# K's second part by a subtraction on VectorE, and context statistics dealt over the steps of self-attention

### Which function is being tuned?

```python
# layer 0
q = _ln(x, sa_ln_g, sa_ln_b)
x = x + _mha(q, q, sa_in_w, sa_in_b, sa_out_w, sa_out_b)        # self-attention, 16 heads of 8
qc = _ln(x, ca_q_ln_g, ca_q_ln_b)
kv = _ln(ctx, ca_kv_ln_g, ca_kv_ln_b)                           # 8 x 1500 x 128
x = x + _mha(qc, kv, ca_in_w, ca_in_b, ca_out_w, ca_out_b)      # cross-attention
x = _fuse_moe(x, ...)                                           # 8 experts, the best 2 per token
# layer 1
xn = layer_norm(x, ln_gamma, ln_beta)
q = xn @ bit_quant(Wq).T + bq
k = ctx @ bit_quant(Wk).T + bk
v = ctx @ bit_quant(Wv).T + bv
x = x + (softmax(q k^T * SCALE) v) @ bit_quant(Wo).T + bo
```

### Which lines change?

K's second part becomes `kf - first part`, rounded to bf16, on VectorE; it was a copy of GpSimd's `kr` to bf16. It now waits for ScalarE alone; GpSimd's third part waits for both. At the start, unit 0's statistics are split: six chunks ahead of the steps, the others after the first step. Units 1 and 2 get theirs in steps 2 to 4 and in step 10. Unit 1's context is normalised by VectorE instead of GpSimd. The memsets of `vaug` move ahead of the steps, and K's second parts for unit 1 out of the maxima tiles to the place behind the query split. The mean of the weights moves into window 3. TensorE gets more matmuls whose result nobody reads (`keep_busy`).

```diff
--- before.py
+++ after.py
@@ -92,6 +92,7 @@
 OUT_AT, LN_AT, ROUTER_AT, GATES_AT, B2_AT = (5, 10), (6, 10), (6, 11), (7, 9), (7, 11)
 LN5_AT, Q2_AT = (0, 10), (1, 10)
 SPLIT2_AT = ((1, 11), (2, 0), (2, 1))
+WABS_AT, GAM_AT = (3, 3), (3, 8)
 TERNARY_AT = ((4, 5), (4, 6), (4, 7), (4, 9), (4, 10), (4, 11), (5, 4), (5, 5), (5, 6), (5, 7), (5, 9))
 TAIL_BACK, TAIL_FORTH, TAIL_OUT, TAIL_LN, TAIL_ROUTER, TAIL_GATES, TAIL_B2 = 1, 3, 5, 9, 11, 18, 20
 TAIL_EXP, V0_PLACE = 15, 10
@@ -534,6 +535,7 @@
                 nc.gpsimd.tensor_tensor(kr[:, c], kf[:, c], ksplit[n.par][:, 0, c], ALU.subtract).then_inc(kr_done, 1)
 
             def k_third_part(n, i):
+                pool.wait_ge(kr_done, n.count(3, i + 1))
                 pool.wait_ge(k2_done, n.count(3, i + 1))
                 c = slice(THIRD * i, THIRD * (i + 1))
                 nc.gpsimd.tensor_tensor(ksplit[n.par][:, 2, c], kr[:, c], ksplit[n.par][:, 1, c],
@@ -579,18 +581,12 @@
             spread_q(0)
             spread_q(1)
             for i in range(SA_STEPS):
+                if i + 2 < B:
+                    spread_q(i + 2)
                 if i == 0:
                     ctx_rstd(u0)
-                if i + 2 < B:
-                    spread_q(i + 2)
-                if i == 3:
+                if i == 4:
                     ctx_rstd(u1)
-                if i == 8:
-                    ctx_rstd(u0 + 2)
-                if i in (4, 5, 6):
-                    ctx_normalise(u1, (i - 4,))
-                if i in (9, 10):
-                    ctx_normalise(u0 + 2, (i - 9,))
 
                 for kind, unit, third in SA_PIECES.get(i - 1, ()):
                     if kind == "k":
@@ -598,9 +594,14 @@
                 for kind, unit, third in SA_PIECES.get(i - 3, ()):
                     if kind == "k":
                         k_third_part(u0, third)
+            ctx_rstd(u0 + 2)
             token_rstd(1)
-            ctx_normalise(u0 + 2, (2,))
-            k_parts(u1, None)
+            for i in range(3):
+                k_rest(u1, i)
+            ctx_normalise(u0 + 2, (0,))
+            for i in range(3):
+                k_third_part(u1, i)
+            ctx_normalise(u0 + 2, (1, 2))
             ctx_rstd(u0 + 3)
             run_windows(0, window)
             token_rstd(3)
@@ -638,6 +639,7 @@
                     for half in range(2):
                         wait(act, kst_loaded[half][n.par], n.par_count(16 * TERMS, 0))
                 wait(act, kr_done, n.count(3, i - 2))
+                wait(act, k2_done, n.count(3, i - 2))
                 c = slice(THIRD * i, THIRD * (i + 1))
                 nc.scalar.activation(kf[:, c], bank[:, 0:THIRD], ACT.Identity, bias=bias_k(n.s + 1)).then_inc(k_evac, 1)
                 nc.scalar.activation(ksplit[n.par][:, 0, c], bank[:, 0:THIRD], ACT.Identity,
@@ -880,9 +882,10 @@
                     last.then_inc(cn_ready, 1)
 
             def k_second_part(n, i):
-                dve.wait_ge(kr_done, n.count(3, i + 1))
+                dve.wait_ge(k_evac, n.count(6, 2 * i + 2))
                 c = slice(THIRD * i, THIRD * (i + 1))
-                nc.vector.tensor_copy(ksplit[n.par][:, 1, c], kr[:, c]).then_inc(k2_done, 1)
+                nc.vector.tensor_tensor(ksplit[n.par][:, 1, c], kf[:, c], ksplit[n.par][:, 0, c], ALU.subtract
+                                        ).then_inc(k2_done, 1)
 
             def reduce_tile(n, j, banks=2):
 
@@ -1053,6 +1056,12 @@
                             max_parts(nxt, 0)
                     if 0 <= k - K_STEP - 1 < 3 and k_unit is not None:
                         k_second_part(k_unit, k - K_STEP - 1)
+                    if n.s == 0 and (n.c, k) == WABS_AT:
+                        nc.vector.tensor_reduce(wabs[:], watt[:, 2], AX.X, ALU.add, apply_absolute_value=True
+                                                ).then_inc(wabs_ready, 1)
+                    if n.s == 0 and (n.c, k) == GAM_AT:
+                        dve.wait_ge(gam_full, 1)
+                        nc.vector.tensor_copy(gam[:], MI[:, 0:4]).then_inc(gam_ready, 1)
                     if n.s == 0 and (n.c, k) in TERNARY_AT:
                         ternary_weights(TERNARY_AT.index((n.c, k)))
                     if n.s == 0 and (n.c, k) == OUT_AT:
@@ -1095,12 +1104,12 @@
             token_stats(0)
             token_normalise(0)
             token_gain(0)
+            nc.vector.memset(vaug[0][:], 1.0)
             dve.wait_ge(ld_mask, 16)
             dve.wait_ge(sa_qp_full, 1)
             nc.vector.tensor_scalar(q_sa[:], MI[:, 0:N], bias_q(0), None, ALU.add).then_inc(sa_q, 1)
-            ctx_stats(u0, every)
-            dve.wait_ge(cstat_ready, u0.count(1, 1))
-            ctx_aggregate(u0)
+            nc.vector.memset(vaug[1][:], 1.0).then_inc(v_ones, 1)
+            ctx_stats(u0, range(6))
 
             for i in range(SA_STEPS):
                 if i < B:
@@ -1120,33 +1129,36 @@
                     if kind == "k":
                         k_second_part(u0, third)
                 if i == 0:
-                    ctx_stats(u1, range(5))
+                    ctx_stats(u0, range(6, NCH))
+                    dve.wait_ge(cstat_ready, u0.count(1, 1))
+                    ctx_aggregate(u0)
                 if i == 1:
                     ctx_normalise(u0, (0, 1))
-                    ctx_stats(u1, range(5, NCH))
                 if i == 2:
                     ctx_normalise(u0, (2,))
+                    ctx_stats(u1, range(4))
+                if i == 3:
+                    ctx_stats(u1, range(4, NCH))
+                if i == 4:
                     dve.wait_ge(cstat_ready, u1.count(1, 1))
                     ctx_aggregate(u1)
-                if i == 6:
+                if i in (6, 7, 8):
+                    ctx_normalise(u1, (i - 6,))
+                if i == 10:
                     ctx_stats(u0 + 2, every)
-                if i == 7:
                     dve.wait_ge(cstat_ready, (u0 + 2).count(1, 1))
                     ctx_aggregate(u0 + 2)
-            for buf in vaug:
-                last = nc.vector.memset(buf[:], 1.0)
-            last.then_inc(v_ones, 1)
             add_projection(0)
             token_stats(1)
             token_normalise(1)
             ctx_stats(u0 + 3, range(5))
             token_gain(1)
             split_q(0)
+            for i in range(3):
+                k_second_part(u1, i)
             ctx_stats(u0 + 3, range(5, NCH))
             dve.wait_ge(cstat_ready, (u0 + 3).count(1, 1))
             ctx_aggregate(u0 + 3)
-            nc.vector.tensor_reduce(wabs[:], watt[:, 2], AX.X, ALU.add, apply_absolute_value=True
-                                    ).then_inc(wabs_ready, 1)
 
 
             first = u0
@@ -1155,12 +1167,8 @@
                 reduce_tile(first, j, banks=4)
                 if j == 3:
                     place_q(first, 1)
-                if j in (1, 4, 7):
-                    k_second_part(first + 1, j // 3)
                 if j == TILES // 2 - 1:
                     max_parts(first, 0)
-            dve.wait_ge(gam_full, 1)
-            nc.vector.tensor_copy(gam[:], MI[:, 0:4]).then_inc(gam_ready, 1)
             run_windows(0, window)
             add_b2(0)
 
@@ -1306,6 +1314,13 @@
                 last.then_inc(vp_full, 1)
                 return v_evac, n.count(3, i + 1)
 
+            def mean_weights(prev):
+
+                misc_free(prev)
+                pe.wait_ge(wabs_ready, 1)
+                mm(MI[:, 0:4], mean_w[:], wabs[:], start=True, stop=True).then_inc(gam_full, 1)
+                return gam_ready, 1
+
             def project_k_apart(n, prev):
 
                 for i in range(3):
@@ -1423,6 +1438,8 @@
                         prev = output_back(prv, prev)
                     if 0 <= k - V_STEP < 3 and nxt is not None:
                         prev = project_v(nxt, k - V_STEP, prev)
+                    if n.s == 0 and (n.c, k) == GAM_AT:
+                        prev = mean_weights(prev)
                     if 0 <= k - CTX_STEP < 3 and ln_unit is not None:
                         prev = transpose_ctx(ln_unit, k - CTX_STEP, prev)
                     if n.s == 0 and (n.c, k) == OUT_AT:
@@ -1460,9 +1477,10 @@
 
             u0, u1 = Unit(0, None, 0), Unit(0, None, 1)
             pe.wait_ge(steady_ready, 1)
-            keep_busy(PO, 28)
+            keep_busy(PO, 40)
             pe.wait_ge(ld_x, 32)
             transpose_tokens(0)
+            keep_busy(PO, 10)
             pe.wait_ge(ld_w, 16)
             pe.wait_ge(hT_ready, 1)
             mm(MI[:, 0:N], watt[:, 0, 0], hT[:], start=True, stop=True).then_inc(sa_qp_full, 1)
@@ -1486,17 +1504,19 @@
                 pieces = SA_PIECES.get(i, ())
                 if i < B:
 
+                    wait(pe, sa_sub, i)
+                    if i >= 2:
+                        keep_busy(SM[:, 0], 3)
                     pe.wait_ge(sa_qbd, i + 1)
                     if i == 0:
                         pe.wait_ge(sa_k, 1)
-                    wait(pe, sa_sub, i)
```

(7 more changed lines are left out.)

### What did one profiled run look like?

One profiled execution on the slowest core, in us unless ns is written; L12 is line 12 of the kernel. 1 busy time (PEld: TensorE's weight loads), 2 busy tenths in 40 slices (PEclk: granted clock), 3 DMA queues, 4 the chain that ended last, 5 costly groups with the idle time before them and its releaser, 6 DMA issues.

```text
span 561.5 us, 16349 instructions
## 1 busy us (share of the span) xinstructions
PE 521.4 (93%) x6692; PEld 391.1 (70%) x6692; DVE 388.6 (69%) x978; ACT 334.0 (59%) x527; POOL 222.0 (40%) x217
## 2 busy tenths in 40 slices
PE   7899847989999999999989999999999999999996
PEld 5787434666776767676768998867667676766775
DVE  3946687788787878778731435888878778687631
ACT  1366204567777676856676444376766676675563
POOL 5589823747685859414060200031404224040000
PEclk8899667899999999999999999999999999999998
DMA  4110636245555454454729501005475754636000
GB/s 158 55 56 11 181 83 138 89 94 144 118 142 120 138 141 114 98 152 116 200 60 230 143 2 31 2 1 145 97 174 118 176 124 106 157 86 143 18 11 9
DMA packets 37886, 58.69 MB, mean 105 GB/s; under 512 B 17973, under 2 KB 21421, under 8 KB 37813
## 3 DMA queue, kind: packets, MB, share of 16 engines
q1 hardware_dynamic: 37492, 57.60, 40.9%
q10 hardware_dynamic: 320, 0.06, 0.1%
HBM read 17.81 MB, written 0.23 MB: 32 GB/s over the span
## 4 chain that ended last, share of the span: by engine, by line
PE 72%; DVE 19%; DMA 3%; ACT 2%; issue 2%; SPq 1%; POOL 0%; DVEq 0%; ACTq 0%
PE PO L1398 15%; PE SM L1383 14%; DVE mxp L890 13%; PE ST L1355 11%; PE MI L1304 8%; PE ST L1586 4%; PE ST L1576 4%; PE MI L1294 3%; DMA cxs<-in_ctx 2%; PE SM L1494 2%; PE MI L1283 2%; PE MI L1330 2%; ACT pts L678 1%; DVE cstat L862 1%; PE ST L1510 1%
## 5 line engine op out<-in xcount | busy, mean ns | idle before, releaser
L890 DVE TENSOR_REDUCE mxp<-SM 112x1 f32<-112x500 f32 x374 | 240.1, 672 | 72.8 <-PE SM L1383 71.8
L678 ACT ACTIVATE pts<-ST 128x896 f32<-128x896 f32 x192 | 171.4, 912 | 31.0 <-PE ST L1355 30.5
L1383 PE MATMUL SM<-kst,qst 96*112 96x500 bf16 x374 | 143.8, 403 | 11.8 <-DVE mxp L890 9.5
L534 POOL TENSOR_TENSOR kr<-kf,ksplit 128x500 f32<-128x500 f32 x48 | 55.9, 1167 | 175.9 <-ACT ksplit L643 175.9
L1355 PEld LDWEIGHTS ST<-qst,kst 98*128 98x128 bf16 x1536 | 96.5, 100 | 27.2 <-issue 4.5
L1355 PE MATMUL ST<-qst,kst 98*128 98x112 bf16 x1536 | 107.7, 214 | 0.7 <-DMA qst<-mrow 0.7
L1398 PE MATMUL PO<-pts,vaug 125*32 125x112 f32 x3072 | 98.7, 266 | 2.2 <-ACT pts L678 1.9
L1383 PEld LDWEIGHTS SM<-kst,qst 96*112 96x112 bf16 x374 | 45.8, 130 | 62.1 <-DVE mxp L890 48.5
L1398 PEld LDWEIGHTS PO<-pts,vaug 125*32 125x32 f32 x3072 | 70.4, 110 | 14.7 <-ACT pts L678 5.3
L525 POOL TENSOR_SCALAR cxs<-cxs,cmv,crstd 125x128 f32<-125x128 f32 x84 | 67.4, 817 | 0.0
L539 POOL TENSOR_TENSOR ksplit<-kr,ksplit 128x500 bf16<-128x500 f32 x48 | 54.4, 1134 | 16.3 <-DVE ksplit L885 16.3
(11 more groups left out here) (161 smaller groups left out, 547.8 us busy)
## 6 DMA issues: line engine op xcount, KB each, us to landing
kst<-ksplit SPq DMA_DIRECT2D x192, 187.5 KB, 3.6
cxs<-in_ctx SPq DMA_DIRECT2D x8, 750.0 KB
xT<-in_ctxT SPq DMA_DIRECT2D x8, 750.0 KB, 6.5
qst<-qall SPq DMA_DIRECT2D x56, 21.0 KB, 1.9
watt<-in_watt SPq DMA_DIRECT2D x1, 768.0 KB, 5.5
cxs<-in_w1T SPq DMA_DIRECT2D x3, 256.0 KB, 6.0
cxs<-in_w2T SPq DMA_DIRECT2D x3, 256.0 KB, 6.7
pts<-in_w1T SPq DMA_DIRECT2D x3, 256.0 KB, 6.4
```

The lines of the kernel that those rows point to most:

```text
L534: nc.gpsimd.tensor_tensor(kr[:, c], kf[:, c], ksplit[n.par][:, 0, c], ALU.subtract).then_inc(kr_done, 1)
L678: nc.scalar.activation(PT[:, k % PTB], ST[:, k % 2, :, 0:4 * PC], ACT.Exp, scale=SCALE).then_inc(exp_done, 1)
L890: nc.vector.tensor_reduce(mxp[:, j // 3, j % 3:j % 3 + 1], tile_bank(j, banks), AX.X, ALU.max).then_inc(sm_red, 1)
L1383: mm(tile_bank(j, banks), qst[n.par][0:SROWS, j // 3], kst[n.par][0:SROWS, j // 3, at:at + THIRD], start=True, stop=True).then_inc(sm_full, 1)
```

### How long did it take before?

| | before |
|---|---|
| time, median of 2 runs | 564.21 us (562.79 to 565.63) |
| the profiled execution: its own time, span | 563.34 us, 561.5 us |
| TensorE (PE) busy | 521.4 us (93%) |
| TensorE weight loads (PEld) busy | 391.1 us (70%) |
| VectorE (DVE) busy | 388.6 us (69%) |
| ScalarE (ACT) busy | 334.0 us (59%) |
| GpSimd (POOL) busy | 222.0 us (40%) |

### Did it help?

The kernel now needs 3.8% more time.

The changed kernel takes 584.07 us (median of 11 runs) and the one before 561.3 us (median of 10): a ratio of 1.0383, 95% interval 1.0344 to 1.0423, so 3.8% slower. The profiled execution of the changed kernel took 585.28 us, with a span of 582.2 us.

The account below looks back on a forecast made before the run. It took TensorE to set the pace in the windows, held up at times by VectorE's maxima; loop 0.5, casts 1 and windows 2.5 summed to 4 us less, 560.2 us, between 555.0 and 565.5 us.

Parts of the forecast that it names:

- The start gets 2 us shorter, of which 1 comes back: Before the first maximum: half of unit 0's statistics and the aggregation leave, about 2 us less, about 1 coming back.
- rstd behind another spreading: Start of self-attention: GpSimd's rstd stands behind another spreading of q, part of the about 1 us that comes back.
- VectorE's normalisation of unit 1 costs less than the statistics it replaces: Self-attention, ahead of the last maximum: normalising a third of unit 1 is shorter than unit 2's statistics, giving back about 1 us.
- A third takes less than the 2.40 us of unit 2's statistics: Ahead of the last maximum: normalising a third of unit 1 is shorter than the 2.40 us of statistics there before.
- The fillers cost 1.5 us: Six steps of self-attention: three filler matmuls of 0.13 us each cost 0.4 us a step where TensorE binds, some 1.5 us.
- The windows give back 2.5 us: Windows: VectorE's 10.0 us wait for GpSimd goes, and a quarter of it should reach TensorE, 2.5 us less.
- The casts leave the maxima tiles: 1 us: Behind the loop: three casts leave the VectorE-bound maxima tiles for a place partly hidden by the query load, about 1 us.

### Why was the prediction wrong?

I had predicted 4 us less, 560.2 us, with 2% for slower by over 2%; the kernel got 3.8% slower, 561.3 to 584.07 us.

**The main cause.** The new order of work in self-attention makes TensorE wait for VectorE's normalisation of the context, once for 3.1 us in step 2 (of the loop's 12) and three times, for 1.3 to 3.2 us, in steps 7 to 9; in two of these waits TensorE's granted clock fell from 1.00 to 0.50. With units 0 and 1 put back into the old order, and all the rest as changed, the kernel took 567.1 us beside 563.3 us for the one before: of 3.8% only 0.5% was left.

**How the 21.1 us at the start of the output projection divide** (78.3 us against 57.2; the first 10.0 us are lost up to the last scores, the other 11.1 behind them):

- 8.7 us is the low clock from 23.4 to 43 us. With nothing but 26 matmuls whose result nobody reads put into the wait of step 2, the last scores of self-attention started at 46.85 us and not 55.54, though the wait ended no sooner (25.4 us, against 25.5). The kernel took 7 us less by the median of four runs, 10 by their ratio to the kernel before.
- about 9.8 us is unit 1's normalisation on VectorE, in steps 7 to 11. Given back to GpSimd, those steps took 13.0 us and not 22.8, and the kernel 9.4 us less by the median of four runs, 12.8 by the ratio. With such fillers in the waits instead, the steps took 19.0 us: so some 6 us are the waits and 3.8 us the clock behind them.
- The remaining 2.6 us are not divided. Single executions differ by about 1 us here in any case: the kernel with K's subtraction alone reaches the last scores at 46.4 us and not 45.5, and its first subtraction runs later, at 47.0 us.

**Point by point.**

- *The start gets 2 us shorter, of which 1 comes back.* The first half is right: the second scores start at 16.87 us, 18.82 before. What I missed is what TensorE does with the lead. It reached the transposes of step 2 earlier, but they could not start earlier, as they need the context: 25.5 us, and 25.2 before. The lead turned into an idle gap. VectorE began to normalise 0.6 us sooner than before (21.53 us, 22.13 before), but beside GpSimd's two spreadings of q, which by the trace cost the third that TensorE waited for about 2.8 us (the third point below). My sum had a price for rstd behind another spreading, and none for the spreading beside the normalisation. No run put that part of the order back alone. I had looked for what VectorE would finish sooner, and not at what TensorE would then wait for.
- *VectorE's normalisation of unit 1 costs less than the statistics it replaces.* The comparison was the wrong one. In the changed kernel each third (2.0 us, with 0.6 us of K's subtraction ahead of it) stands between two pieces of TensorE's work: normalisation of a head's output, subtraction, context, transposes, one after the other. It was on GpSimd before, off that path, and done two steps ahead.
- *A third takes less than the 2.40 us of unit 2's statistics.* It does, with 2.0 us, but without delay it would be 1.1 us. VectorE's normalising instruction has a median of 335 ns, but up to 1717 ns in the changed kernel. In step 2 eight of them took 4.88 us beside GpSimd's two spreadings of q (3.34 us in all). Before, eight took 2.90 us. The long ones are those beside an instruction of GpSimd, and end as it does: at 23.24 and 24.88 us, where the spreadings ended at 23.15 and 24.79, and at 57.86, 63.74 and 71.61 us in unit 1's thirds, where GpSimd's third part of K ended at 57.79, 63.66 and 71.53. The Trainium skill, "SBUF — State Buffer", section "SBUF: two separate sides", says that VectorE in a two-port mode and GpSimd share one pair of ports under an exclusive lock, and that the loser stands still; by that rule, moving work from GpSimd to VectorE beside GpSimd's own work gains less than the short durations promise. The trace agrees: each long instruction started after GpSimd's and ended 0.07 to 0.09 us after it. No run changed this alone.
- *The clock.* It was no term of my sum. The page before showed it at 0.6 in two slices, and I read it as a given. It was the largest single loss. The Trainium skill, "TensorE: Matmul & The Clock Gate", section "HAM oscillation — how this bites in real kernels", says that gaps in TensorE's work make it start the next piece at half its clock; here it fell in a 3.1 us gap and in a 3.2 us one.
- *The fillers cost 1.5 us.* Right in size or smaller: with them and the old order the last scores start at 46.6 us, 45.5 before, and about 1 us lies between single executions there.
- *The windows give back 2.5 us.* They did not show it: 408.2 us before and 408.5 after from the second window to the last. Window 0 alone took 3.2 us less (53.7 and 56.9 us), at a mean clock of 1.00 and not 0.91, which was in no term of the sum; what kept the clock up there was not tested. VectorE's wait for GpSimd fell by 5.4 us, but TensorE's wait for the maxima stayed (9.5 and 10.4 us). With the subtraction alone the ratio was 0.9968 (0.9928 to 1.0007), which neither shows a gain of 2.5 us nor rules it out; that run's windows took 408.2 us as well. The step that failed was to take a share of one engine's idle time as time of the kernel, without a wait of TensorE that ended at it.
- *The casts leave the maxima tiles: 1 us.* The gain is there, and the price was missed: from the first tile to the first scores of window 0 it takes 13.6 us and not 14.6, but between the output projection and the first tile 24.0 us and not 20.5. The subtractions and statistics behind the query split (2.8, 1.4 and 0.9 us) end later than the load of the queries did: 5.1 us from the end of the split to the placing of q, 3.8 before. And VectorE's normalisation of the tokens took 2.86 us and not 1.39, beside GpSimd's rest of K. Putting the work behind the loop back into the old order made the stretch from the output projection to the first tile 3.7 us shorter, but the spans were the same.

**The range.** 555 to 565.5 us covered only changes of VectorE's work by its own durations. A reordering in a stage where the engines hand work round in turn, with the clock already at 0.6 nearby, called for a range with a long side to slower.

### What carries over to other kernels?

When a change lets the critical engine start a step earlier, look for the next thing that it waits for: if that does not move too, the lead is an idle gap, and here an idle gap of 3 us on TensorE cost 8.7 us more in clock. Work moved to another engine is only cheap if it is off the path there; compare where it stands in the order, not the sums of busy time. For VectorE look also at what GpSimd runs at that moment: two instructions of 0.33 us took 1.7 us each here, and by the trace they make nearly all of the 3.1 us gap. And where a wait of TensorE can't be shortened, fillers in the wait itself are worth trying: here they gave back 13.7 us of the 21.6 that the change costs at the 564.03 us of that comparison.

### What did the runs show of the hardware?

- The clock took long to return. In the changed kernel it was 0.50 from about 23.4 to 43 us, though TensorE was busy without a gap from 26 us on; in the kernel before it fell near 20 us, after 1.7 us idle at 17 to 18.8 us, and was back at 23 to 24 us. What sets the length was not tried.
- Idle time and wait are not the same price. The run with fillers in step 2 ended that wait at 25.4 us, the changed kernel at 25.5 us, with the same instructions waiting, and they differed by 8.7 us twenty microseconds later.
- A VectorE instruction can last as long as GpSimd's beside it. The normalising instruction (125x128 f32) took 0.33 us alone, 1.70 and 1.72 us beside spreadings of q of 1.71 and 1.70 us, and 1.2 us beside a third part of K of 1.17 us. Statistics instructions on the same tiles stayed at 0.27 to 0.28 us beside a spreading (19.95 to 20.80 us, before).
